# The last five layers of an eight-layer network in one instruction block, each layer's head placed among the last steps of the layer ahead of it, and one product moved ahead of another in the quantised layer

## The diff under test

1. The layers m1, x2, f2, x3 and f3 are written as generators, one for each engine, that give control back behind each slot, step, quarter or expert. `expert_programs`, `cross_attention_programs`, `routed_ffn_programs`, `perceiver_attention_programs` and `top2_moe_programs` return a tuple `Programs(s, gpsimd, vector, scalar, tensor)`.
2. The five share one block. In it every engine works in the order of one function, `in_turn`. In m1's last batch six slots of x2 follow each of the four experts. Nine steps of f2's head stand among x2's last slots, the first behind slot 122 of the 193. Each of f2's last steps is followed by one quarter of x3, and nine pieces of f3's first preparation stand each behind one of x3's last quarters.
3. In f2 the output has a single bank (`OUT0`), the spread weights get a bank of their own (`OUT0 + 1`), and DVE's add of a batch's result moves from step 3 to step 2 of the next batch, ahead of that step's products. The lead of its steps is one batch instead of two. ACT scales the two weights in its first two steps.
4. Waits are added where a block's end stood: f2's statistics on x2's rows, f2's first bank uses on x2's last maxima and last turned queries, x3's on f2's added rows and turned weights, f3's on x3's output banks, x2's on m1's last step.
5. `f3_w1` and `f3_w3` use the storage of `f1_w1` and `f1_w2`. SP starts the late transfers when x2's last rows are out.
6. In f0 `down` is split in `turn_hidden` and `down`, and the next batch's `up` stands between them.

The core of the diff:

```diff
+def advance(program, slots_):
+    for _ in range(slots_):
+        next(program, None)
+
+def alongside(program, other, each):
+    for _ in program:
+        advance(other, each)
...
 def quantised_ffn_layer(K, W, loaded):
...
-                for b in range(B + 1):
-                    if b < B:
-                        up(b)
-                    if b + 1 < B:
-                        turn_rows(b + 1)
-                    if b >= 1:
-                        down(b - 1)
+                up(0)
+                turn_rows(1)
+                for b in range(B):
+                    if b >= 1:
+                        turn_hidden(b - 1)
+                    if b + 1 < B:
+                        up(b + 1)
+                    if b >= 1:
+                        down(b - 1)
+                    if b + 2 < B:
+                        turn_rows(b + 2)
+                turn_hidden(B - 1)
+                down(B - 1)
...
-    WB = MISC
+    OUT, WB, PREP = OUT0, OUT0 + 1, MISC + 1
...
+        for b, n in fifths(1, 3):
+            if n == 2 and alive(b - 1):
+                x = K.X[:, (b - 1) * S:b * S]
+                dve.wait_ge(s["down_ps"].sem, s["down_ps"].after(b - 1))
+                nc.vector.tensor_tensor(x, K.PS[:, OUT, 0:S], x, ALU.add).then_inc(s["added"].sem, 1)
...
+        def in_turn(m1, x2, f2, x3, f3):
+            advance(m1, 1)
+            alongside(m1, x2, 6)
+            for slots_ in (X2_FIRST, X2_GATE, X2_PLACE):
+                advance(x2, slots_)
+                advance(f2, 1)
+            for _ in range(F2_EARLY):
+                advance(x2, X2_FINISH)
+                advance(f2, 1)
+            finish(x2)
+            advance(f2, F2_ALONE)
+            alongside(f2, x3, 1)
+            advance(x3, X3_ALONE)
+            for _ in range(STAGES3):
+                advance(x3, 1)
+                advance(f3, 1)
+            finish(x3, f3)
+
+        with nc.Block() as block:
+
+            @block.sync
+            def _(sp):
+                sp.wait_ge(x2.s["rows_out"].sem, x2.s["rows_out"].after(B - 1))
+                load_late(sp)
...
+            @block.tensor
+            def _(pe):
+                in_turn(*(layer.tensor(pe) for layer in (m1, x2, f2, x3, f3)))
...
+X2_FIRST, X2_GATE, X2_PLACE, X2_FINISH, F2_EARLY, F2_ALONE, X3_ALONE = 122, 14, 3, 2, 6, 27, 33
+REUSED = {"f3_w1": "f1_w1", "f3_w3": "f1_w2"}
```

More of the change, by code:

```diff
@@ L11 @@
+from collections import namedtuple
 from contextlib import ExitStack
@@ L110, in software_pipeline, with staged_pipeline @@
     main(B - 1, 1, None)
+def staged_pipeline(eng, prep, main):
+    all_stages(prep(0, 0))
+    with eng.Fori(0, B // 2 - 1) as i:
+        all_stages(main(2 * i, 0, prep(2 * i + 1, 1)))
+        all_stages(main(2 * i + 1, 1, prep(2 * i + 2, 0)))
+    all_stages(main(B - 2, 0, prep(B - 1, 1)))
+    yield
+    yield from main(B - 1, 1, None)
 def all_stages(stages):
@@ L576, in _ @@
                     load_all(sp)
-            inputs, more = loaded(name), loaded("more") if load_all is not None else None
             @block.gpsimd
             def _(pool):
[L582 to L598, removed]
-                        nc.gpsimd.tensor_tensor(x, x, bias["o"][:].unsqueeze(1).broadcast_to([P, T, D]), ALU.add).then_inc(s["x"].sem, 1)
-                    if n == 10 and alive(b + 1):
-                        pool_place_max(K, pool, steps, s, h, b + 1)
@@ L754 @@
+                finish(own.tensor(pe))
 F0 = 512
@@ L2157, in routed_ffn_layer, with routed_ffn_programs @@
+def routed_ffn_programs(K, tiles, W, loaded, rows_done, maxima_read, turned_read):
+    nc = K.nc
+    per = dict(row_norm=1, logits=1, scores=1, weights=1, split=1, wT_ps=1, wT=1, up_a=STEPS2, up_b=STEPS2, g=STEPS2, ha=STEPS2, wb=STEPS2 - 1, h=STEPS2 - 1,
+               down_ps=STEPS2, added=1)
     s = {n: K.rising("signal_" + n, k) for n, k in per.items()}
-    s.update(ln_signals(K))
+    s.update({n: K.rising("signal_" + name, 1) for n, name in dict(stats="row_stats", rstd="row_scale", xn="rows", xnT_ps="rowsT_ps", xnT="rowsT").items()})
@@ new lines, in scalar @@
+    def scalar(act):
+        for value, sem in loaded:
+            act.wait_ge(sem, value)
+        nc.scalar.activation(W["f2_sd"][:], W["f2_sd"][:], ACT.Identity, scale=tg[0:HE2]).then_inc(scaled.sem, 1)
+        yield
+        nc.scalar.activation(W["f2_wd"][:], W["f2_wd"][:], ACT.Identity, scale=tg).then_inc(scaled.sem, 1)
+        yield
+        yield
+        for b, n in fifths(1, 2):
+            if alive(b):
+                rows, cols_ = part(b, n)
+                gate, _ = banks(b, n)
+                act.wait_ge(s["up_a"].sem, s["up_a"].after(b, n + 1))
+                old = earlier(b, n, 2)
+                if old:
+                    act.wait_ge(s["ha"].sem, s["ha"].after(*old))
+                nc.scalar.activation(g[rows, (b * STEPS2 + n) % 2, cols_], K.PS[rows, gate, cols_], ACT.Silu).then_inc(s["g"].sem, 1)
+            if n == 0 and alive(b):
+                act.wait_ge(s["wT_ps"].sem, s["wT_ps"].after(b))
+                nc.scalar.activation(wT[:, b % 2], K.PS[0:SPLIT2, PREP, S:S + S // 2].bitcast(BF16), ACT.Copy).then_inc(s["wT"].sem, 1)
+            if n == 1 and alive(b + 1):
+                u = (b + 1) % 2
+                act.wait_ge(s["xnT_ps"].sem, s["xnT_ps"].after(b + 1))
+                nc.scalar.activation(K.norm["xnT"][:, u, :], K.PS[:, PREP, 0:S], ACT.Copy).then_inc(s["xnT"].sem, 1)
+            if n == 2 and alive(b + 1):
+                u = (b + 1) % 2
+                act.wait_ge(s["logits"].sem, s["logits"].after(b + 1))
+                act.wait_ge(s["row_norm"].sem, s["row_norm"].after(b + 1))
+                for t in range(T):
+                    ins = nc.scalar.activation(th[:, t], K.PS[:, PREP, S + S // 2 + t * NE2:S + S // 2 + (t + 1) * NE2], ACT.Tanh, scale=rr[:, u, t:t + 1])
+                ins.then_inc(s["scores"].sem, 1)
+            yield
```

2021 lines of the change are left out of this document (1032 added, 989 removed).

## What the kernel has to compute

```python
x = x + tanh(g_xattn[0]) * xattn0(ln(x), ctx, mask)   # x0: 16 heads of 8
x = x + tanh(g_ffn[0])   * ffn0(ln(x))                # f0: ternary weights, rows rounded to 8 bits, 512 hidden
x = x + tanh(g_xattn[1]) * xattn1(ln(x), ctx, mask)   # x1: 8 heads of 64
x = x + tanh(g_ffn[1])   * ffn1(ln(x))                # f1: latent causal attention, then m1: 4 experts, best one
x = x + tanh(g_xattn[2]) * xattn2(ln(x), ctx)         # x2: 16 heads of 8, biases, output projection
x = x + tanh(g_ffn[2])   * ffn2(ln(x))                # f2: 16 experts of 64, best 8, and a shared one
x = x + tanh(g_xattn[3]) * xattn3(ctx, ln(x), mask)   # x3: x queries the context and itself, 2 heads of 64
x = x + tanh(g_ffn[3])   * ffn3(ln(x))                # f3: 8 experts of 256, best 2
```

## The kernel as it stood

| what | value |
|---|---|
| median of 3 runs | 1538.62 us (1537.19 to 1545.67) |
| the profiled execution | 1539.81 us |
| its span, first to last instruction | 1537.8 us |
| mean granted TensorE clock | 0.885 |
| PE busy | 1272.3 us, 83% |
| DVE busy | 832.1 us, 54% |
| ACT busy | 635.0 us, 41% |
| POOL busy | 606.8 us, 39% |
| DMA | 16.85 MB, mean 11 GB/s |

### Profiler output for the unedited kernel

The page is one execution under the profiler, slowest core; times in us unless marked ns, Lnnn a source line. Parts: engine busy times, 40 slices in busy tenths (PEclk is TensorE's granted clock), DMA queues, the critical chain, the costliest instruction groups (busy, mean ns, idle before and its releaser), DMA issues. The chain is left out here.

```text
span 1537.8 us, 26378 instructions
## 1 busy us (share of the span) xinstructions
PE 1272.3 (83%) x9557; PEld 876.8 (57%) x9595; DVE 832.1 (54%) x2611; ACT 635.0 (41%) x1304; POOL 606.8 (39%) x1148
## 2 busy tenths in 40 slices
PE   6998654799999467788899888886999589898997
PEld 3444222377788333444688644432887257788886
DVE  6777376455542256664466567742555343355554
ACT  1666453355544224555222236753222355333322
POOL 4342363766552566753334333412330676100000
PEclk9999855799999658989899869975999799899999
DMA  4300000000000000000000000002000000000000
GB/s 128 125 2 1 1 0 0 1 1 1 1 1 1 0 1 1 2 2 1 1 0 0 1 1 1 1 1 85 38 0 1 1 1 1 1 1 0 0 0 28
DMA packets 15336, 16.85 MB, mean 11 GB/s; under 512 B 6403, under 2 KB 12564, under 8 KB 14582
## 3 DMA queue, kind: packets, MB, share of 16 engines
q1 hardware_dynamic: 15222, 15.34, 3.2%
HBM read 14.28 MB, written 1.05 MB: 10 GB/s over the span
## 5 line engine op out<-in xcount | busy, mean ns | idle before, releaser
L492 DVE TENSOR_REDUCE x_minus_max<-banks 128x2 f32<-128x512 f32 x256 | 168.5, 686 | 76.7 <-PE banks L478 75.1
L500 ACT ACTIVATE x_probs<-banks 128x512 f32<-128x512 f32 x256 | 149.3, 605 | 121.3 <-PE banks L484 119.7
L478 PE MATMUL banks<-x_kT,x_qT 32*128 32x256 bf16 x512 | 96.7, 305 | 37.4 <-DVE x_minus_max L492 19.1
L2937 PE MATMUL banks<-xnT,w_f_w 128*128 128x256 f32 x512 | 124.2, 390 | 0.0
L2937 PEld LDWEIGHTS banks<-xnT,w_f_w 128*128 128x128 f32 x512 | 96.1, 197 | 11.5
L1715 DVE CUSTOM_DVE_ANT_0 f_masked_scores<-banks,hide_later_keys 128x128 f32<-128x128 f32 (+1 forms) x256 | 78.6, 352 | 42.7 <-PE banks L1817 41.8
L484 PE MATMUL banks<-x_qT,x_kT 32*128 32x256 bf16 x512 | 93.8, 294 | 6.0 <-ACT x_probs L500 5.0
L2912 ACT ACTIVATE f_gate<-banks 128x512 f32<-128x512 f32 x64 | 38.2, 597 | 130.6 <-PE banks L2937 130.6
L1755 ACT ACTIVATE f_probs<-banks 128x384 f32<-128x384 f32 x128 | 61.4, 495 | 73.9 <-PE banks L1823 73.6
L2878 DVE TENSOR_TENSOR f_hiddenT<-banks,f_gate 128x512 f32<-128x512 f32 x64 | 44.0, 689 | 73.5 <-ACT f_gate L2912 73.1
L2945 PE MATMUL banks<-w_f_w,f_hiddenT 128*128 128x128 f32 x512 | 69.7, 279 | 15.1 <-DVE f_hiddenT L2878 15.1
(11 more groups left out here) (513 smaller groups left out, 3159.3 us busy)
## 6 DMA issues: line engine op xcount, KB each, us to landing
w_f_w<-in_f_w SPq DMA_DIRECT2D x5, 1024.0 KB, 6.8
out<-x_resident SPq DMA_DIRECT2D x1, 1024.0 KB, 5.1
x_resident<-in_x SPq DMA_DIRECT2D x1, 896.0 KB, 6.0
context_rows<-in_ctx SPq DMA_DIRECT2D x1, 768.0 KB, 4.8
contextT<-in_ctxT SPq DMA_DIRECT2D x1, 672.0 KB, 8.5
w_f_wg<-in_f_wg SPq DMA_DIRECT2D x1, 544.0 KB, 4.8
w_f_wu<-in_f_wu SPq DMA_DIRECT2D x1, 544.0 KB, 5.6
w_f_wd<-in_f_wd SPq DMA_DIRECT2D x1, 512.0 KB, 6.1
```

The source lines that it names most:

```text
L478: mm = nc.tensor.matmul(K.PS[:, SMAX0 + m % 2, t * S:(t + 1) * S], h["qT"][r, c % 3, g, t * P:(t + 1) * P], h["kT"][r, c % 3, g, :], start ...
L492: K.nc.vector.tensor_reduce(h["nm"][:, b % 2, :, n], K.PS[:, SMAX0 + n % 2, :].rearrange("p (t n) -> p t n", t=T), AX_X, ALU.max, negate=T ...
L500: K.nc.scalar.activation(h["p"][:, n % (2 * HG)], K.PS[:, ST0 + n % 2, :], ACT.Exp).then_inc(s["p"].sem, 1)
L2937: mm = nc.tensor.matmul(K.PS[:, 2 * (e % 2) + k, c * S:(c + 1) * S], W[name][:, e * HE3 + c * P:e * HE3 + (c + 1) * P], K.norm["xnT"][:, u ...
```

## On the chip

Change in run time: -3.0%.

The changed kernel takes 1494.04 us, the median of four runs (1491.7 to 1496.42), against 1538.61 before: 0.970 of it, 95% interval 0.9665 to 0.9738. It is **44.6 us faster**, where 37 were forecast. Taken a second time on another chip, beside the experiments, it was 0.973 (0.9703 to 0.9753). The profiled execution took 1496.23 us, its span is 1493.3, and the mean granted clock is 0.906 instead of 0.885. Busy times hardly move (PE 1264.7 us, DVE 831.6, ACT 635.6): the same work with less idle time between. In what follows, the layer whose work is already running is the host, and the next layer, whose head is placed among it, the guest.

What follows compares the result with a forecast made beforehand. Bound: TensorE and DVE in x2, TensorE in f2, and four seams of 57.8 us with 35 us of TensorE idle. Terms -5 -3 -7.5 -14.5 -7 = -37 from the median 1538.62 give 1502 us; range 1486 to 1523.

Steps and rivals of the forecast that it cites:

- x2 to f2: Seam of 13.9 us: f2's head goes among x2's last 48 slots, -7.5 us; -5 with both charges whole, -9.6 with neither.
- I take 0.7 a round: f0: up issued ahead of down saves 0.7 us in each of some seven rounds, -5; bounds 0 and 12.
- m1 to x2: Seam of 12.8 us: x2's head moves between expert steps of m1's last batch, -3 us; bounds -6 and -1.
- So I charge 3.4 us again: m1 to x2: m1's next up product queues behind TensorE's wait for weights DVE scales, charged 3.4 us.
- in a stretch where it runs at clock 0.55 ... so all of it counts: x2's end: TensorE's 4.3 us of added f2 work is charged whole, being busy 40.22 of 50.2 us.
- the clock stays up: Rival, chance 0.15: filled seams keep TensorE's clock up, pricing 10 us at x2's end and 2 at its start; 1490.
- f2 to x3: Longest seam, 25.5 us: 15 quarters of x3's head go beside f2's last 15 steps, -14.5 us; bounds -11.6 and -18.
- f2 ends at 1193.9 + 7.5: f2 to x3: TensorE's moved x3 work, 7.5 us at full clock, lengthens f2, which ends at 1201.4.
- I expect 3.5 behind f2's end: f2 to x3: of the 6.5 us chain from second latent projection to first score, 3.5 stay exposed after f2.
- x3 to f3: Seam of 5.6 us: 0.9 moved, 2.3 saved if TensorE comes warm out of x3, -7 us; -4.7 without the clock.
- 0.9 to move: x3 to f3: TensorE's 1.58 us of seam work at clock 0.58 counts as 0.9 us to move.
- half is given back: Rival, chance 0.20: waiting head slots hold up the host layer behind them, so half of the 37 is lost; 1520.

Runs made afterwards that it cites:

- the run with waits at first use: Changed kernel, but TensorE waits for x2's scaled weights and x3's setup where first used, not at either program's start: 1491.71 us, 0.9698 of before.
- Seventeen fillers more: Kernel with the two waits at first use, plus x2's clearing moved later and 17 unread products in x2's last two batches: 1477.83 us, 0.9611 of before.

## Review

### Why the prediction was right, step by step

The direction, its mechanism (serial heads that leave TensorE idle, hidden in the old layer's work) and the range held. The sum of 37 against 44.6 hides five terms that were mis-sized, two too low and three too high, and 2.0 us of clock in x2 that no step had and that scatter explains: that the sum came near is in part luck. (Its best ends add up to 53, not 50, and x2 to f2 with both charged whole is -5.5, not -5; neither changes the forecast.)

- **f0, -5 forecast, 7 measured.** The step that failed is "I take 0.7 a round": the first up products of five rounds come 5.8 us apart (203.2 to 232.4) where they came 6.9 apart (204.5 to 238.8): 1.0 a round. That lies between what was taken and DVE's bound of 5.3. One gap of 1.05 us was too small a measure: the row ahead of it in the earlier trace rows has 2.47, and over the whole of f0 DVE waited 11.5 us for the gates before and 4.2 behind the change, 7.3 less, about the whole gain.
- **m1 to x2, -3 forecast, 1.9 measured and nothing that lasts by the run that undoes it.** "So I charge 3.4 us again" named the right wait; it is 4.5, since DVE reaches the scaling late, and DVE's clearing behind it delays m1's next hidden product. Both were curable: 5.4 us came with the wait and the clearing moved.
- **x2 to f2, -7.5 forecast, 15 measured.** The seam went whole, as forecast. The step that failed is "in a stretch where it runs at clock 0.55 ... so all of it counts": with f2's products in it the clock rises ahead of x2's end in five of the seven profiled executions without fillers, and the stretch takes no longer than without them; in the two where it doesn't they cost 4.7 us. The prediction had charged 6.3 in all and 1.1 were gained instead, so the term came out twice as large by the clock, which the prediction had as a rival and not in the sum. That was half of the rival "the clock stays up"; its other half, x2's start, did not happen (0.53 over the first 30 us, 0.50 before). The table's change, charged with 0.5 us, costs TensorE 1.4 (a wait of 2.06 us instead of 0.69). The Trainium skill, "ScalarE: Activation LUTs", section "What ACT_TABLE_LOAD costs", would have 2.66 us for a switch with its drain; here the load begins 0.01 us behind the activation ahead of it (1040.84 + 0.38, then 1041.23) and the next activation 0.01 us behind the load, so 1.3 us is the whole switch, and the measurement decides.
- **f2 to x3, -14.5 forecast, 11.7 measured.** Two steps failed. "f2 ends at 1193.9 + 7.5" looks right, since f2 takes 125.9 us instead of 118.8, 7.1 more; but that is luck. Only 3.3 of them are x3's products (TensorE busy 72.20 + 49.83 instead of 118.75), and 3.9 are x3's first wait in TensorE's queue, which no step had. And of the chain, "I expect 3.5 behind f2's end": it is 6.7, since the second latent projection starts only behind f2's last product, so all of it is exposed, the prediction's own worst bound. Without the wait (the run with waits at first use) f2 takes 120.3 us and the stretch 127.2, 17.1 under before.
- **x3 to f3, -7 forecast, 5.7 measured.** The clock came as forecast (16 products in 3.62 us, has 6.43). "0.9 to move" left out POOL's queue, where f3's inverse deviation stands ahead of x3's maximum rows, three quarters too soon: x3's tail lost 3.9 us there against the run without it, and up to 12 in the others.

The rival "half is given back" names what happened in three places, but they sum to some 12 us (4.5, 3.9 and 3.9), and the clock at x2's end, with f0's larger gain, paid for it. Nothing fell to the lower clock in f2 for more than the 3.4 us behind the wait.

### What to carry to other kernels

When a layer's head is placed among another's work, look at the first instructions of each of its programs: a wait that cost nothing at a block's start stands in front of the host's next product. Put each wait where its value is first used, cut setup in pieces no longer than the host's slack, and ask of every piece what stands behind it in the same queue. Count the steps of each engine's program too: where one has fewer, the guest's pieces stand sooner in its queue than on the engines that it waits for. Here extra products in a thin stretch cost 4.7 us, cost nothing or gained, as the clock went; price them at both clocks, and don't trust one profile of such a stretch, since the same code took 48.8 and 52.8 us, and 55 and 61.

### What the runs showed of the hardware

- TensorE's clock at x2's end has two courses with the same code: 54.7 to 55.3 us, or 61, from one kernel to another that differs elsewhere only. Seventeen fillers more bring it to 48.8 or 52.8. The Trainium skill, "TensorE: Matmul & The Clock Gate", section "Loop structure matters more than you think", says that whether matmuls stay warm is set by the loop around them; the clocks of 0.72 without the fillers and of 0.95 and 0.86 with them agree; that one code has two courses doesn't follow from it.
- DVE's scalings of 128x128 tiles at x2's start took 0.19 to 0.28 us each in the two runs that have x2's head behind m1, where POOL stood idle beside them. With POOL's products and clears beside them the first two took 0.50 and 0.65 us, and the last (the output bias) 0.74 in the changed kernel and 1.84 with the waits at first use; it took 1.83 in the run with x3 behind f2 as well, which leaves that wait alone, so the wait isn't the reason. Which of POOL's instructions it collides with was not tried.
